# An earlier bank copy on ScalarE in the third layer, and the last layer's end by halves with its normalising moved to other engines

### What does this kernel compute?

```python
# third layer: node-specific weights from a 16-column embedding, K = 3 powers of A
w = jnp.einsum('nd,dkio->nkio', embedding, weight)
x_g = jnp.einsum('knm,bmc->bnkc', A_stack, x)          # A_stack = I, A, 2AA - I
out = jnp.einsum('bnki,nkio->bno', x_g, w) + b
x = _layernorm(x + out, axis=-1)
# fourth layer, L = 2
for i in range(L):
    h = jnp.einsum('mn,bnf->bmf', A, z)
    z = jax.nn.relu(jnp.einsum('bmf,fg->bmg', h, weights[i]))
x = _layernorm(x + z, axis=-1)
```

### Which lines change?

In the third layer ScalarE's step for the transposed input of tile t+1 is divided. The raw copy out of banks 2 and 3 comes before the scaling of round 1 of tile t, the rounding after it, both ahead of the row scales that ScalarE applies in that round. In the fourth layer the copy between the two products, the features product, and the residual go by halves of the nodes, each with its own semaphore count; the last spread is divided, with the features of the unit before between its halves. VectorE normalises its half of the first pair, then goes through residual, statistics and scales of the other three, and normalises its half of the last pair. GpSimd normalises the other half of pairs 0 and 3 and one half of pair 1; ScalarE does the other half of pair 1 and all of pair 2, one graph of one node tile per instruction, scale and shift in one. The mean is taken with its sign reversed, so that centring is an addition.

```diff
@@ the order of ScalarE in the third layer
-                def turned(t):
-                    raw = XX[:, :, :, :].rearrange("p b k f -> p b (k f)")
+                def turned_out(t):
                     act.wait_ge(kT_ready, t + 1)
+                    act.activation(RAWK, PS[:, turn_banks, :].rearrange("p a (b c) -> p (a b) c", c=P), ACT.Copy).then_inc(k_raw, 1)
+
+                def turned_high(t):
                     if t >= 2:
                         act.wait_ge(y_ready, unit(t - 1, 0))
-                    act.activation(raw, PS[:, turn_banks, :].rearrange("p a (b c) -> p (a b) c", c=P), ACT.Copy).then_inc(k_raw, 1)
                     act.wait_ge(k_raw, t + 1)
-                    act.activation(KH[:, t % 2, :, :], raw, ACT.Copy).then_inc(k_h, 1)
+                    act.activation(KH[:, t % 2, :, :], RAWK, ACT.Copy).then_inc(k_h, 1)
...
+                turned_out(0)
+                turned_high(0)
+                inputs(1)
                 for t, j in rounds:
-                    if j is None:
-                        turned(t)
-                        if t == 0:
-                            inputs(1)
-                    else:
+                    if j is not None:
+                        if j == 1 and t + 1 < NT:
+                            turned_out(t + 1)
                         scaled(t, j)
+                        if j == 1 and t + 1 < NT:
+                            turned_high(t + 1)
                         if j == 3 and t + 2 < NT:
                             inputs(t + 2)
@@ the fourth layer: ScalarE
                 def lt_copy(u):
-                    act.wait_ge(lt_ready, 2 * u + 2)
-                    act.activation(LT[:, u % 4, :], two_banks("spread", u).rearrange("p a c -> p (a c)"), ACT.Copy).then_inc(lt_out, 1)
+                    for half in range(2):
+                        act.wait_ge(lt_ready, 2 * u + half + 1)
+                        act.activation(LT[:, u % 4, half * HALF:(half + 1) * HALF], two_banks("spread", u)[:, half, :],
+                                       ACT.Copy).then_inc(lt_out, 1)
+
+                def x4_apply(q, first, n):
+                    act.wait_ge(x4_shift, q)
+                    for i in range(first, first + n):
+                        g = 2 * NT * q + i
+                        x = X4[:, i // 2, (2 * q + i % 2) * F:(2 * q + i % 2 + 1) * F]
+                        act.activation(x, x, ACT.Identity, bias=LN_B[:, g:g + 1], scale=LN_Y[:, g:g + 1]).then_inc(x4_doneA, 1)
...
+                x4_apply(1, NT, NT)
+                x4_apply(2, 0, 2 * NT)
@@ VectorE
+                def x4_scale(q, nth):
+                    centre, scale = x4_norm(dve, q, 1)
...
                 for q in range(BP):
-                    dve.wait_ge(z_r, BP + q + 1)
-                    dve.scalar_tensor_tensor(X4[:, :, tile(q)], product(BP + q), 0.0, X3[:, :, tile(q)],
-                                             ALU.max, ALU.add).then_inc(z2_out, 1)
-                    dve.wait_ge(z2_out, q + 1)
+                    for half in range(2):
+                        c = slice(4 * half, 4 * half + 4)
+                        dve.wait_ge(z_r, 2 * (BP + q) + half + 1)
+                        dve.scalar_tensor_tensor(X4[:, c, tile(q)], product(BP + q)[:, c, :], 0.0, X3[:, c, tile(q)],
+                                                 ALU.max, ALU.add).then_inc(z2_out, 1)
+                    dve.wait_ge(z2_out, 2 * q + 2)
                     first = 2 * NT * q
                     norm_stats(dve, lambda i: X4[:, (i - first) // 2, (2 * q + i % 2) * F:(2 * q + i % 2 + 1) * F],
                                range(first, first + 2 * NT))
-                    norm_scales(dve, 2 * NT, first)
-                    centre, scale = x4_norm(dve, q, 1)
-                    centre().then_inc(x4_centredD, 1)
...
+                    norm_scales(dve, 2 * NT, first, -0.5)
+                    if q == 0:
+                        x4_scale(0, 1)
+                x4_scale(BP - 1, 2)
@@ GpSimd
                 for q in range(BP):
-                    centre, scale = x4_norm(pool, q, 0)
+                    g = slice(2 * NT * q, 2 * NT * (q + 1))
                     norm_rstd(pool, 2 * NT, 2 * NT * q, 2 * BP + len(NORMS) + q + 1)
-                    centre().then_inc(x4_centredP, 1)
-                    pool.wait_ge(x4_centredP, q + 1)
                     pool.wait_ge(ln_rstd, 2 * BP + len(NORMS) + q + 1)
-                    scale().then_inc(x4_doneP, 1)
+                    if q in (1, 2):
+                        pool.tensor_tensor(LN_B[:, g], LN_M[:, g], LN_Y[:, g], ALU.mult).then_inc(x4_shift, 1)
+                    if q != 2:
+                        centre, scale = x4_norm(pool, q, 0)
+                        nth = (1, 2, None, 3)[q]
+                        centre().then_inc(x4_centredP, 1)
+                        pool.wait_ge(x4_centredP, nth)
+                        scale().then_inc(x4_doneP, 1)
@@ TensorE
                 def features(u):
                     layer, q = u // BP, u % BP
-                    pe.wait_ge(lt_out, u + 1)
-                    for t in range(NT):
...
+                    for half in range(2):
+                        pe.wait_ge(lt_out, 2 * u + half + 1)
+                        for t in range(4 * half, 4 * half + 4):
...
+                        ins.then_inc(z_r, 1)
...
-                for kind, u in layers[EARLY:]:
+                for kind, u in layers[EARLY:-3]:
...
+                two_banks_free("spread", NB - 1)
+                pe.wait_ge(z1_l, BP)
+                spread_nodes(NB - 1, range(NT), [0])
+                two_banks_free("features", NB - 2)
+                features(NB - 2)
+                spread_nodes(NB - 1, range(NT), [1])
+                two_banks_free("features", NB - 1)
+                features(NB - 1)
```

More of the change, by code:

```diff
@@ L166, in spread_feature, with norm_apply @@
             return ap.unsqueeze(3).broadcast_to([ap.shape[0], ap.shape[1], ap.shape[2], F])
-        def norm_apply(engine, x, n_at, tiles, graphs):
+        def norm_apply(engine, x, n_at, tiles, graphs, centre=ALU.subtract):
             def scale(t):
@@ L172, in norm_apply @@
             v = x.rearrange("p t (b f) -> p t b f", f=F)
-            return (lambda: engine.tensor_tensor(v, v, scale(LN_M), ALU.subtract),
+            return (lambda: engine.tensor_tensor(v, v, scale(LN_M), centre),
                     lambda: engine.tensor_tensor(v, v, scale(LN_Y), ALU.mult))
@@ L1399, in program @@
         turn_banks = slice(2, 4)
+        RAWK = XX[:, :, :, :].rearrange("p b k f -> p b (k f)")
         def four(g):
@@ L1431, in x4_norm @@
         def x4_norm(engine, q, half):
-            return norm_apply(engine, X4[:, 4 * half:4 * half + 4, tile(q)], 2 * NT * q + 8 * half, 4, 2)
+            return norm_apply(engine, X4[:, 4 * half:4 * half + 4, tile(q)], 2 * NT * q + 8 * half, 4, 2, ALU.add)
+        x4_doneA, x4_shift = sem("x4_doneA"), sem("x4_shift")
         with nc.Block() as block:
@@ L1436, in _, with normalised @@
             def _(sp):
+                def normalised(q):
+                    if q == 0:
+                        sp.wait_ge(x4_doneP, 1)
+                        sp.wait_ge(x4_doneD, 1)
+                    if q == 1:
+                        sp.wait_ge(x4_doneP, 2)
+                        sp.wait_ge(x4_doneA, NT)
+                    if q == 2:
+                        sp.wait_ge(x4_doneA, 3 * NT)
+                    if q == 3:
+                        sp.wait_ge(x4_doneP, 3)
+                        sp.wait_ge(x4_doneD, 2)
                 for b in range(B):
-                    sp.wait_ge(x4_doneP, b // 2 + 1)
-                    sp.wait_ge(x4_doneD, b // 2 + 1)
+                    if b % 2 == 0:
+                        normalised(b // 2)
                     sp.dma_start(out[b].rearrange("(t p) f -> p t f", p=P), X4[:, :, b * F:(b + 1) * F]).then_inc(stored, 16)
@@ L1460, in low_parts @@
                     pool.wait_ge(k_h, t + 1)
-                    pool.tensor_tensor(KL[:, t % 2, :, :], XX[:, :, :, :].rearrange("p b k f -> p b (k f)"), bits(KH[:, t % 2, :, :]), ALU.subtract).then_inc(k_l, 1)
+                    pool.tensor_tensor(KL[:, t % 2, :, :], RAWK, bits(KH[:, t % 2, :, :]), ALU.subtract).then_inc(k_l, 1)
                 def add_scaled(t, g):
@@ L1590, in _ @@
                     elif u < BP:
-                        act.wait_ge(z_r, u + 1)
+                        act.wait_ge(z_r, 2 * u + 2)
                         act.activation(NH[:, :, tile(u)], product(u), ACT.Relu).then_inc(z1_h, 1)
+                x4_apply(1, NT, NT)
+                x4_apply(2, 0, 2 * NT)
             @block.vector
@@ L1656, in _ @@
                                              ALU.max, ALU.subtract).then_inc(z1_l, 1)
-                for q in range(BP):
-                    dve.wait_ge(z_r, BP + q + 1)
-                    dve.scalar_tensor_tensor(X4[:, :, tile(q)], product(BP + q), 0.0, X3[:, :, tile(q)],
```

(40 more changed lines are left out.)

### What does the profiler show before the change?

One profiled execution on the slowest core, in us unless ns is written; L12 is line 12 of the kernel. 1 busy time (PEld: TensorE's weight loads), 2 busy tenths in 40 slices (PEclk: granted clock), 3 DMA queues, 4 the chain that ended last, 5 costly groups with the idle time before them and its releaser, 6 DMA issues. The chain is left out here.

```text
span 901.4 us, 10005 instructions
## 1 busy us (share of the span) xinstructions
PE 740.9 (82%) x3518; PEld 506.5 (56%) x3518; DVE 439.6 (49%) x982; ACT 336.2 (37%) x628; POOL 293.2 (33%) x265
## 2 busy tenths in 40 slices
PE   3956985898897549899898983997888888899990
PEld 3646874666664448533232322786666666678880
DVE  1484353777448741245464666311355464562165
ACT  1741212445464121256353542222233536363110
POOL 0430001445365420000003149001356565651055
PEclk9967995999999669999998996899999899999995
DMA  8200002000000000000000000000000000000013
GB/s 278 80 14 1 1 1 93 1 1 1 1 1 1 0 1 1 1 0 1 1 0 1 0 12 38 1 1 1 0 1 1 1 1 0 1 1 1 1 24 70
DMA packets 12949, 14.36 MB, mean 16 GB/s; under 512 B 9680, under 2 KB 9680, under 8 KB 12896
## 3 DMA queue, kind: packets, MB, share of 16 engines
q1 hardware_dynamic: 11408, 11.61, 4.0%
q10 hardware_dynamic: 1488, 2.06, 0.8%
HBM read 11.57 MB, written 2.10 MB: 15 GB/s over the span
## 5 line engine op out<-in xcount | busy, mean ns | idle before, releaser
L1619 DVE SCALAR_TENSOR_TENSOR arena<-PS,WT,arena 128x256 f32<-128x256 f32 x160 | 77.4, 484 | 88.0 <-PE PS L1736 64.3
L1329 DVE TENSOR_REDUCE arena<-PS 128x1 f32<-128x1024 f32 x64 | 75.5, 1220 | 76.3 <-PE PS L1165 76.3
L1252 ACT ACTIVATE arena<-PS,arena 128x1024 f32<-128x1024 f32 x64 | 70.8, 1110 | 72.4 <-DVE arena L1329 72.4
L1165 PE MATMUL PS<-arena 64*128 64x512 f32 x256 | 77.4, 626 | 4.8 <-ACT arena L1252 2.5
L163 POOL TENSOR_TENSOR LN_Y<-LN_V,CN 128x16 f32<-128x16 f32 (+1 forms) x17 | 50.2, 2951 | 87.6 <-DVE LN_V L155 87.6
L1723 PE MATMUL PS<-WH,KH 128*128 128x512 f32 x128 | 55.4, 432 | 25.4 <-ACT XX L1537 20.7
L1549 ACT ACTIVATE SY<-PS,WT 128x256 f32<-128x256 f32 x96 | 38.5, 471 | 100.2 <-DVE arena L1619 100.2
L1272 POOL TENSOR_TENSOR arena<-arena 128x128 f32<-128x128 f32 x32 | 12.9, 403 | 188.0 <-DVE arena L1333 188.0
L1183 PE MATMUL PS<-arena 128*64 128x512 f32 x256 | 63.6, 620 | 1.2 <-POOL arena L1272 1.1
L1165 PEld LDWEIGHTS PS<-arena 64*128 64x128 f32 x256 | 28.5, 187 | 51.4 <-issue 32.0
L1723 PE MATMUL PS<-WH,KL 128*128 128x512 f32 x128 | 52.2, 408 | 0.0
(11 more groups left out here) (265 smaller groups left out, 1631.4 us busy)
## 6 DMA issues: line engine op xcount, KB each, us to landing
arena<-in_adj_tr SPq DMA_DIRECT2D x8, 512.0 KB, 8.3
arena<-in_x_tr SPq DMA_DIRECT2D x4, 512.0 KB, 9.3
arena<-in_x_nat SPq DMA_DIRECT2D x1, 2048.0 KB, 8.4
out<-arena SPq DMA_DIRECT2D x8, 256.0 KB, 3.0
arena<-in_w SPq DMA_DIRECT2D x2, 512.0 KB, 4.2
WT<-in_weights ACTq DMA_DIRECT2D x1, 739.0 KB, 8.3
arena<-in_h_tr ACTq DMA_DIRECT2D x2, 256.0 KB, 10.6
CN<-in_consts ACTq DMA_DIRECT2D x1, 507.0 KB, 5.2
```

The source lines that it names most:

```text
L1165: ins = pe.matmul(banks("S", 2 * i + par)[:, half, :], KT[q % 2][r, tile(m)], QT[q % 2][r, c], start=True, stop=True)
L1252: act.activation(EF[2 * (i % RING) + par], banks("S", 2 * i + par).rearrange("p a c -> p (a c)"), ACT.Exp, bias=NMX[:, i, par:par + 1], ac ...
L1329: dve.tensor_reduce(NMX[:, i, par:par + 1], banks("S", 2 * i + par), AX.XY, ALU.max, negate=True).then_inc(max_ready, 1)
L1619: dve.scalar_tensor_tensor(acc, PS[:, four_banks(t, j), d * F:(d + 1) * F], WT[:, e:e + 1], acc, ALU.mult, ALU.add).then_inc(acc_step, 1)
```

### What were the times without the change?

| | us |
|---|---|
| time, median of 3 runs (lowest, highest) | 904.74 (903.09, 904.85) |
| the profiled execution's own time | 903.21 |
| its span | 901.4 |
| busy in the span: PE, DVE, ACT, POOL | 740.9, 439.6, 336.2, 293.2 |
| first products of the third layer's rounds begin | 628.32 |
| last products of the kernel end | 878.80 |
| GpSimd's last normalising ends | 897.19 |
| mean granted clock of TensorE over the span | 0.906 |

### What happened to the run time?

Faster: a run takes 2.9% less time than it did.

| | before | after |
|---|---|---|
| time, median (lowest, highest), us | 903.91 (902.92, 904.85), 4 runs | 877.49 (874.46, 881.96), 4 runs |
| ratio to before, 95% interval | | 0.9712 [0.9668, 0.9756] |
| the profiled execution's own time, its span, us | 903.21, 901.4 | 874.46, 872.7 |
| span until the third layer's first products, us | 628.32 | 629.39 |
| from there to the first spread that waits for the normalised last tile, us | 178.68 | 156.60 |

The change made the kernel faster by 26.4 us between the medians. The three last rows divide the span of the profiled executions by the starts of the same products in the chain of waits: the third layer lost 22.1 us, the end 7.7, and the span ahead of both, where nothing was changed, was 1.1 longer.

What follows compares the result with a forecast made beforehand. The prediction took TensorE to bound the third layer and VectorE to set the pace at the end. It summed 904.7 - 18 - 6.5 to about 880 us, range 872 to 890.

Steps and rivals of the forecast that it cites:

- The raw copy's waits would vanish: Third layer: TensorE's seven waits for ScalarE's raw copy, 20.7 us in sum, vanish with the copy ahead of round 1's scaling.
- A slow stretch of TensorE behind the waits would go, perhaps 6 us: Third layer: 24 products behind the wait took 4.47 us against 2.97 elsewhere; over the tiles perhaps 6 us more gained.
- Waits for GpSimd's low parts would give back 5.5 us: Third-layer tiles with row scales: starting 4.4 us earlier overruns a 2.6 us slack by about 1.8, three times.
- The third layer would gain 18 us, 14 to 24: Third layer as a whole: a gain of about 18 us, range 14 to 24.
- The end would gain 6.5 us: Kernel's end: last pair's power about 9 us earlier without normalising between, some 2.4 us lost to stores; 6.5 us counted.
- GpSimd's last power: Kernel's end: the last pair's power, no longer held 9.3 us behind the third's, would end about 9 us earlier.
- VectorE's own work per pair: Kernel's end: without normalising between, VectorE's work is some 4.6 us a pair, where a pair had come every 9.31.
- four stores and not two come at the end: Kernel's end: four stores follow close on each other instead of two, costing some 2.4 us.
- The strongest way to be slower: Third layer: ScalarE, parked on the transposes, delays GpSimd's terms; low parts late in all seven tiles, near 910 us; slower 0.03.

Runs made afterwards that it cites:

- the three edits at the end: Low parts ahead of row scales, plus ScalarE normalising the third pair by graph, stores awaiting their own graph, VectorE centring both last-pair halves; 868.60 us, again 868.90.

### Why was the prediction right?

The kernel fell from 903.91 to 877.49 us, and in six further runs of the changed kernel to 879.59; 880 had been forecast. The main cause is that TensorE no longer waits in the third layer for the raw copy that frees its banks: seven waits, 20.7 us, became 0.5 us when ScalarE made that copy before its scaling instead of after it. With that alone the kernel took 883.48 us against 903.37. In the main the mechanism came out as forecast. The closeness of the sum owes something to luck: the 18 us forecast for the third layer lie between the two measured gains, 17.4 and 22.1, and at the end one size was three times too large (2.4 us for 0.8).

- **The raw copy's waits would vanish.** They did. Whether the rounding behind the copy comes ahead of the scaling too or after it made no difference: in the version with GpSimd's low parts first (below) the third layer took 151.26 us and 151.36.
- **A slow stretch of TensorE behind the waits would go, perhaps 6 us.** This was right in kind and depends on the execution. In one profile of the changed kernel all four slow stretches of before were gone, and the third layer gained 22.1 us, 7.3 beyond the waits; in another three came back behind the new waits, and it gained 17.4 us, 2.6 beyond them.
- **Waits for GpSimd's low parts would give back 5.5 us.** In three tiles GpSimd computes a power of 2.9 us for the row scales before the low parts, which TensorE, starting earlier, would then wait for. These waits measured 5.4 us. With the low parts computed ahead of the power they were gone and the kernel took 869.58 us; with the power done twice they grew by 8.9 us and it took 889.89. What the forecast left out here is that such a wait can bring the lower clock with it, 4.7 us in the three tiles of one execution; over five traces of kernels with these waits it did so behind 10 of 15.
- **The third layer would gain 18 us, 14 to 24.** It gained 17.4 and 22.1 in two profiles. The forecast's own terms, 20.7 + 6 - 5.5, add up to 21.2; why 18 was taken it did not say, and the lower figure fits only because slow stretches came back in some executions.
- **The end would gain 6.5 us.** It gained 7.7 in the profile, and with this part alone the kernel took 896.14 us against 903.37. GpSimd's last power, which sets the last pair's normalising, came 8.6 us earlier relative to the fourth layer's first spread; 9 had been forecast. VectorE's own work per pair was put at 4.6 us: where the features were ready two pairs began 4.50 us apart, in the changed kernel the last two 5.75, with 1.0 of the difference in small steps beside GpSimd's normalising. That four stores and not two come at the end was to cost 2.4 us, for which the forecast showed no row. From the end of GpSimd's normalising to the last instruction it was 5.0 us instead of 4.2, so 0.8: the third pair's stores began ahead of the last normalising.
- **One step was not in the forecast: what halves and moved normalising do for each other.** The halves alone (copy, features product and residual by halves of the nodes) shortened the end by 0.4 us, the moved normalising alone by 4.5, both by 7.7. The forecast took VectorE's work as the only limit once the normalising was moved; without the halves the third pair waited for TensorE's features.
- **The strongest way to be slower** was low parts late in all seven tiles, for 910 us. They were late only in the three where the power stands ahead of them.

The remaining differences between runs stay open in part. Slow stretches in the third layer explain 4.7 us between two executions of the changed kernel. Another 4 us, from 626.0 to 630.3 us at the third layer's first products, arise before anything that was edited, and were not followed.

The runs point to a better version than either kernel: the changed one with GpSimd's low parts ahead of its row scales, at 869.58 and 866.74 us on two chips, ratios 0.9631 and 0.9592.

### What carries over to other kernels?

When one engine's copy frees banks or buffers that another waits for, put it ahead of the work that can wait, as soon as its input can be ready, and then ask which queue the wait moves to: here it moved to GpSimd, where one long instruction stood ahead of the one that was waited for. Count a wait of TensorE at more than its length, since the clock behind it may fall: removing the last short waits gave 10 us where the waits themselves were 5.4. Earlier input for an engine is worth little while its own chain is the limit (0.4 us here alone, 3.2 once the chain was shorter), so look at two such changes together.

### What did the runs show of the hardware?

- TensorE's waits of about 1.8 us for the low parts were followed by a granted clock of 1.00 in one execution and of 0.50, 1.2 GHz, in the slowest 2 us in another; over five traces of kernels with these waits 10 of 15 were followed by the lower clock. When they were 2.9 us longer each, all three were, with 0.50 to 0.53. Twelve products after an equal wait took 3.00 us in the one execution and 4.57 in the other.
- The power of 128x16 values took GpSimd 2.9 us, and 3.27 us where VectorE had begun to subtract the mean from 128x512 values some 0.2 us before. How long GpSimd had stood before it is not what decides: behind 3.65 us it took 2.91 us for the second pair and 3.27 with VectorE normalising every pair. With that normalising all four powers of the fourth layer took 3.27 us, with it moved only the first and the last pair's.
- A step of VectorE on 128x16 values that takes 0.17 us took 0.91 us while GpSimd normalised the second pair, at the same place in the trace with the three edits at the end; with copy, features and residual undivided GpSimd was idle beside the third pair's step, and it took 0.17 us. The Trainium skill, "GPSIMD Engine Reference", in its table of specifications, says that GpSimd shares its SBUF interfaces with VectorE, with contention where VectorE reads two SBUF inputs; the rows agree with it.
